# A graph layer's update phase: node groups regrouped from the front, two bias steps moved ahead

## The edit

Groups of four tiles now start at tile 0. Pair `g` is attended in step `g` for `g` from 0 to 23, always at a width of 512, and in the last step all eight heads of the last tile (53 nodes) are attended together in `attend_few`, from buffers loaded with 28 transfers once pair 22 is attended. The bias of the first layer, `b3 + u @ W3[384:448]`, is made in the setup phase. The bias of the values is added into `sums` and `tail_sums` by VectorE at the start of the edge phase, behind the first one-hot block and ahead of the edge loop. Both sets of constants are loaded in the setup and the node phase. In step 0 the order on TensorE is now first layer, `aggregate(1)`, `second_layer(0)`, `attend(0)`.

```diff
 setup_phase:
+                    sp.dma_start(w3u[:, :], a["W3"][3 * P:3 * P + 64, :]).then_inc(b3_in, 16)
+                    sp.dma_start(u_col[:, :], a["u"][0:1, :].rearrange("a k -> k a")).then_inc(b3_in, 16)
+                    sp.dma_start(c["b3"][:, :], a["b3"].rearrange("(k f) -> f k", f=P)).then_inc(b3_in, 16)
...
+                dve.wait_ge(b3_done, 1)
+                link(nc.vector.tensor_tensor(c["b3"][:, :], ps_b3[:, 0:FH // P], c["b3"][:, :], ALU.add))
...
+                for j in range(FH // P):
+                    last = nc.tensor.matmul(ps_b3[:, j:j + 1], w3u[:, j * P:(j + 1) * P], u_col[:, :], start=True, stop=True)
+                last.then_inc(b3_done, 1)
 edge_pass, VectorE:
+            def add_value_bias():
+                link = Chain(dve, sems["bias_step"], 0, 6)
...
             one_hot(0, 0, G)
+            if first:
+                add_value_bias()
 update_phase:
 def pair_place(g):
+    return g % PAIRS, g // FIN * WIDE
+def last_group_of(t):
+    return t // FIN * FIN + PAIRS - 1 if t < NT - 1 else NPAIR      # NPAIR = 24
 SyncE:
+                def load_few(j):
+                    n0 = (NT - 1) * P
+                    for h in (2 * j, 2 * j + 1):
+                        load_head(h, n0, LAST, few_a[:, h, :], few_b[:, h, :, :], few_in)
+                    sp.dma_start(few_tail[:, j, :], qT_d[2 * j * TW:(2 * j + 2) * TW, n0:N]).then_inc(few_in, 16)
...
                 load_xT(0)
                 load_pair(0)
                 load_xT(1)
+                load(0)
                 load_pair(1)
-                load(0)
                 load(1)
...
-                    for g in pairs_of(t):
-                        if g + 2 < NPAIR:
-                            sp.wait_ge(s["attended"], g + 1)
-                            load_pair(g + 2)
+                    if t + 2 < NPAIR:
+                        sp.wait_ge(s["attended"], t + 1)
+                        load_pair(t + 2)
+                    if t == NPAIR - 2:
+                        sp.wait_ge(s["attended"], t + 1)
+                        for j in range(PAIRS):
+                            load_few(j)
 TensorE:
+                def attend_few():
+                    pe.wait_ge(s["few_made"], 1)
+                    pe.wait_ge(s["yT_ready"], NPAIR - 1)
+                    for j in range(PAIRS):
+                        to = ps_a[0][:, j * LAST:(j + 1) * LAST]
+                        nc.tensor.matmul(to, c["tail_sums"][:, j, :], few_tail[:, j, :], start=True, stop=False, skip_group_check=True)
+                        for b in range(FB):
+                            for k in range(2):
+                                last = nc.tensor.matmul(to[k * TW:k * TW + VW, :], c["sums"][:, b, 2 * j + k, :], few_b[:, 2 * j + k, b, :],
+                                                        start=False, stop=(b == FB - 1), skip_group_check=True)
+                    last.then_inc(s["attended"], 1)
...
-                for j in range(FH // P):
-                    last = nc.tensor.matmul(ps_s[:, j:j + 1], w3u[:, j * P:(j + 1) * P], u_col[:, :], ...)
-                last.then_inc(s["b3_done"], 1)
                 aggregate(0)
...
-                    for g in pairs_of(t):
-                        attend(g)
-                        if g < PAIRS - 1:
-                            turn_y(g)
+                        aggregate(1)
+                        second_layer(0)
+                        attend(0)
+                    else:
+                        if t < NPAIR:
+                            attend(t)
+                        else:
+                            attend_few()
 ScalarE, step 23:
+                    if t == NPAIR - 1:
+                        spread_few()          # waits for the 28 transfers
 VectorE, step 23:
+                    if t + 1 == NPAIR:
+                        few_heads()           # waits for spread_few
 VectorE, ahead of the steps: the four steps of the value bias and the addition into b3 are gone
```

More of the change, by code:

```diff
@@ L162, in setup_phase @@
         ps_hi = l.ps("ps_hi", [P, 512])
+        ps_b3 = l.ps("ps_b3", [P, 512])
+        w3u = l.sb("w3u", [64, FH])
+        u_col = l.sb("u_col", [64, 1])
+        b3_in = l.sem("b3_in")
+        b3_done = l.sem("b3_done")
         dst_in = l.sem("dst_in")
@@ L184, in _ @@
                 sp.dma_start(c["w1b"][:, :], a["W1"][D:D + ED, :]).then_inc(src_in, 16)
+                with nc.allow_non_contiguous_dma(reason="a column of the global features and a bias"):
+                    sp.dma_start(w3u[:, :], a["W3"][3 * P:3 * P + 64, :]).then_inc(b3_in, 16)
+                    sp.dma_start(u_col[:, :], a["u"][0:1, :].rearrange("a k -> k a")).then_inc(b3_in, 16)
+                    sp.dma_start(c["b3"][:, :], a["b3"].rearrange("(k f) -> f k", f=P)).then_inc(b3_in, 16)
                 sp.wait_ge(src_in, 48)
@@ L352, in _ @@
                 sp.dma_start(sharp[:, 0:H], rows(a["temperature"], P, H)).then_inc(weights_in, 16)
+                sp.dma_start(c["bv_all"][:, :], rows(a["bqkv"], P, D, 2 * D)).then_inc(weights_in, 16)
                 def store_qT(t, n, p, r):
@@ L853, in count @@
                     nc.vector.tensor_reduce(hot_sum[p][:, :, :], hot[p][:, :, 0:n, :].rearrange("e l u w -> e l w u"), X, ALU.add).then_inc(hot_summed, 1)
+            def add_value_bias():
+                link = Chain(dve, sems["bias_step"], 0, 6)
+                by_head = c["bv_all"][:, :].rearrange("f (h e) -> f h e", h=H)
+                half = FB // 2
+                for k in range(2):
+                    blocks = window[k][:, :].rearrange("f (b h e) -> f b h e", b=half, h=H)
+                    last = nc.vector.tensor_tensor(blocks, by_head.unsqueeze(1).to_broadcast([P, half, H, HD]),
+                                                   c["sums"][:, k * half:(k + 1) * half, :, 0:1].to_broadcast([P, half, H, HD]), ALU.mult)
+                    link(last)
+                for k in range(2):
+                    blocks = window[k][:, :].rearrange("f (b h e) -> f b h e", b=half, h=H)
+                    values = c["sums"][:, k * half:(k + 1) * half, :, 1:VW]
+                    last = nc.vector.tensor_tensor(values, values, blocks, ALU.add)
+                link(last)
+                for k in range(2):
+                    at = k * TW
+                    last = nc.vector.tensor_tensor(window[0][at:at + TW, 0:P].rearrange("f (j e) -> f j e", e=HD),
+                                                   c["bv_all"][at:at + TW, :].rearrange("f (j k e) -> f j k e", k=2, e=HD)[:, :, k, :],
+                                                   c["tail_sums"][at:at + TW, :, at:at + 1].to_broadcast([TW, H // 2, HD]), ALU.mult)
+                    link(last)
+                for k in range(2):
+                    at = k * TW
+                    last = nc.vector.tensor_tensor(c["tail_sums"][at:at + TW, :, at + 1:at + VW], c["tail_sums"][at:at + TW, :, at + 1:at + VW],
+                                                   window[0][at:at + TW, 0:P].rearrange("f (j e) -> f j e", e=HD), ALU.add)
+                link(last)
+                link.end()
             one_hot(0, 0, G)
+            if first:
+                add_value_bias()
             def body(q, i, p, n):
@@ L960 @@
 WIDE = FIN * P
+NPAIR = NT - 1
+assert NPAIR % FIN == 0 and PAIRS == FIN
 def pair_place(g):
[L965 to L985, removed]
+    return g % PAIRS, g // FIN * WIDE
+def last_group_of(t):
+    return t // FIN * FIN + PAIRS - 1 if t < NT - 1 else NPAIR
 def update_phase(nc, m, c, a, d, w):
     with Memory(nc, "u_") as l:
-        w2, w3, w3u, u_col, w4, wproj, gate_w = (w[k] for k in ("w2", "w3", "w3u", "u_col", "w4", "wproj", "gate_w"))
-        b2, b3, bv_all, b4_all, gamma_all, shift_all = (w[k] for k in ("b2", "b3", "bv_all", "b4_all", "gamma_all", "shift_all"))
+        w2, w3, w4, wproj, gate_w = (w[k] for k in ("w2", "w3", "w4", "wproj", "gate_w"))
+        b2, b3, b4_all, gamma_all, shift_all = w["b2"], c["b3"], w["b4_all"], w["gamma_all"], w["shift_all"]
         bproj_all, beta_all, gate_b_all = (w[k] for k in ("bproj_all", "beta_all", "gate_b_all"))
@@ L999, in update_phase @@
         tail = [l.sb(f"tail{p}", [P, WIDE]) for p in range(2)]
+        few_a = head_a[0][:, 0:H * LAST].rearrange("f (h n) -> f h n", h=H)
+        few_b = head_b[0][:, :, :].rearrange("f b n -> f (b n)")[:, 0:H * FB * LAST].rearrange("f (h b n) -> f h b n", h=H, b=FB)
+        few_tail = tail[0][:, 0:PAIRS * LAST].rearrange("f (j n) -> f j n", j=PAIRS)
         yT = [l.sb(f"yT{p}", [P, WIDE]) for p in range(2)]
@@ L1043, in update_phase @@
         tail_in = [l.sem(f"tail_in{p}") for p in range(2)]
+        few_in = l.sem("few_in")
         stored = [l.sem(f"stored{b}") for b in range(FIN)]
@@ L1093, in load_xT, with load_head @@
                     sp.dma_start(xT[p][:, :, 0:r], d["xT"][t * P:(t + 1) * P, :].rearrange("k (c n) -> k c n", c=2)[:, :, 0:r]).then_inc(xT_in[p], 16)
```

(101 more changed lines are left out.)

69 lines of the change are left out of this document (20 added, 49 removed).

## The computation

```python
xn = layernorm(x)
# messages along the edges, averaged per node
e   = relu(concat(xn[src], edge_attr) @ W1 + b1) @ W2 + b2
agg = segment_sum(e, dst) / max(count(dst), 1)
h   = relu(concat(xn, agg, u[0]) @ W3 + b3) @ W4 + b4      # u[0]: one row for all nodes
gnn = layernorm(h + xn) * gamma + beta
# attention in second-order form, 8 heads of 32
q, k, v = split(xn @ Wqkv.T + bqkv)
qn, kn  = scaled unit vectors of q and k
v1      = concat(1, v) / N
y   = 0.5 * (qn x qn) . sum_n(kn x kn x v1) + s2 * qn . sum_n(kn x v1) + s4 * sum_n(v1)
mix = (y[1:] / y[0]) @ Wproj.T + bproj
x   = x + gnn + mix
x   = x + moe(layernorm(x))                                 # 16 experts, top 2
```

## Baseline

| what | value |
|---|---|
| median of 3 runs | 1742.52 us (1740.9 to 1744.05) |
| profiled execution, its span | 1741.43 us, 1739.6 us |
| busy PE, DVE, ACT, POOL over the span | 88%, 62%, 37%, 33% |
| edge phase: first gather, last addition into `acc` | 321.98 us, 857.58 us |
| update phase: first matmul, first matmul of its last first layer | 862.81 us, 1315 us |
| busy PE in 860 to 880, 880 to 900, 900 to 920 | 12.85, 13.60, 7.72 us of 20 |
| granted TensorE clock in the same | 0.67, 0.50, 0.67 |
| bytes moved in the same | 94, 104, 126 GB/s |
| busy PE and clock in 1000 to 1100 | 98.12 us of 100, 1.00 |
| bias of the values on VectorE (L1559 to L1570) | 869.10 to 872.81 us |
| step 0's `attend` at a width of 128, matmuls of L1189 | 1.92 us a pair, at the lower clock |
| step 1's `attend` at a width of 512, matmuls of L1189 | 3.63 us a pair |

### Profiler output for the unedited kernel

One profiled execution on the slowest core, in us unless ns is written; L12 is line 12 of the kernel. 1 busy time (PEld: TensorE's weight loads), 2 busy tenths in 40 slices (PEclk: granted clock), 3 DMA queues, 4 the chain that ended last, 5 costly groups with the idle time before them and its releaser, 6 DMA issues. The chain is left out here.

```text
span 1739.6 us, 26512 instructions
## 1 busy us (share of the span) xinstructions
PE 1532.6 (88%) x7494; PEld 894.3 (51%) x7495; DVE 1079.5 (62%) x2170; ACT 643.0 (37%) x1227; POOL 578.7 (33%) x643
## 2 busy tenths in 40 slices
PE   4899999679999999999759999999997089999686
PEld 2344443223333333333346777777775089999632
DVE  5888887246666666666535777787776534444266
ACT  1222332334444444444324554545452022333232
POOL 3000000477777777777300001010101511111274
PEclk9999999689999999999869999999998589999955
DMA  2233221698888888888455667676651388222154
GB/s 93 70 91 93 84 90 57 206 300 267 256 266 262 263 262 263 259 261 254 133 115 116 147 157 161 156 161 158 154 138 60 113 266 279 69 72 70 58 150 133
DMA packets 161526, 285.37 MB, mean 164 GB/s; under 512 B 25127, under 2 KB 98204, under 8 KB 161452
## 3 DMA queue, kind: packets, MB, share of 16 engines
q1 hardware_dynamic: 109596, 143.96, 29.9%
q0 software_dynamic: 42640, 132.14, 24.0%
q10 hardware_dynamic: 9216, 8.39, 1.6%
HBM read 238.71 MB, written 45.69 MB: 163 GB/s over the span
## 5 line engine op out<-in xcount | busy, mean ns | idle before, releaser
L767 POOL DMA_INDIRECT e_hid<-proj_kept,n_src x416 | 397.5, 956 | 412.0 <-issue 407.4
L782 PE MATMUL e_ps_h<-n_w1b,e_attr 128*128 128x512 f32 x832 | 391.7, 613 | 28.4 <-DMA e_attr<-in_attrT 19.6
L864 DVE TENSOR_TENSOR e_hid<-e_ps_h,e_hid 128x1024 f32<-128x1024 f32 x207 | 251.0, 1222 | 155.4 <-PE e_ps_h L782 126.7
L896 ACT ACTIVATE e_hid<-e_hid 128x1024 f32<-128x1024 f32 x207 | 218.8, 1057 | 296.4 <-DVE e_hid L864 294.6
L782 PEld LDWEIGHTS e_ps_h<-n_w1b,e_attr 128*128 128x128 f32 x832 | 150.6, 192 | 272.5 <-issue 188.5
L1656 POOL DMA_INDIRECT rows_kept<-u_z,u_row x50 | 50.0, 1000 | 444.4 <-DVE u_row L1546 413.9
L1922 ACT ACTIVATE m_hT<-m_ps_h,w_b 128x128 f32<-128x128 f32 x256 | 73.1, 368 | 197.7 <-PE m_ps_h L1883 197.7
L1437 DVE TENSOR_TENSOR u_head_b<-u_head_a,u_head_b 128x2048 f32<-128x2048 f32 (+2 forms) x56 | 112.5, 2015 | 38.8 <-ACT u_head_b L1324 38.8
L1153 PE MATMUL u_ps_h<-u_xT,v_w 128*128 128x128 f32 (+1 forms) x800 | 125.7, 281 | 6.5 <-issue 5.6
L1883 PEld LDWEIGHTS m_ps_h<-m_zT,m_w_tile 128*128 128x128 f32 x1024 | 125.9, 194 | 4.9 <-DVE m_zT L1950 1.7
L1883 PE MATMUL m_ps_h<-m_zT,m_w_tile 128*128 128x128 f32 x1024 | 126.6, 277 | 1.0 <-DVE m_zT L1950 1.0
(11 more groups left out here) (304 smaller groups left out, 1974.4 us busy)
## 6 DMA issues: line engine op xcount, KB each, us to landing
e_attr<-in_attrT SPq DMA_DIRECT2D x34, 768.0 KB, 6.5
u_head_b<-qT_kept SPq DMA_DIRECT2D x80, 256.0 KB
w_w<-in_ew SPq DMA_DIRECT2D x32, 512.0 KB, 6.0
u_head_a<-qT_kept SPq DMA_DIRECT2D x40, 256.0 KB
m_z<-rows_kept ACTq DMA_DIRECT2D x64, 128.0 KB, 2.1
outs_kept<-m_y POOLq DMA_DIRECT2D x64, 128.0 KB, 2.2
e_hid<-proj_kept,n_src POOLq DMA_INDIRECT x416, 4.1
proj_kept<-a_proj SPq DMA_DIRECT2D x24, 256.0 KB, 2.0
```

The costliest lines, as they stand in the source:

```text
L767: nc.gpsimd.indirect_dma_start(out=hid[slot][0:r, lane, :], out_offset=None, in_=d["proj"][:, :], in_offset=bass.IndirectOffsetOnAxis(ap=c ...
L782: last = nc.tensor.matmul(ps_h[j][0:r, lane % 2, :], attr[p][:, at:at + r], w1b[:, :], start=True, stop=True)
L864: last = nc.vector.tensor_tensor(hid[slot][:, 2 * j:2 * j + 2, :], ps_h[j][:, :, :], hid[slot][:, 2 * j:2 * j + 2, :], ALU.add)
L896: last = nc.scalar.activation(hid[slot][:, 2 * j:2 * j + 2, :], hid[slot][:, 2 * j:2 * j + 2, :], ACT.Relu)
```

## Forecast, written ahead of the run

TensorE waits at the update phase's start and is nearly full from step 2, so a late start moves the end one for one. From 1742.52 us, 22 less 3.5, about 19 us, gives 1723 us, between 1715 and 1733.

## On the chip

Run time went down by 1.5%.

The changed kernel takes 1713.78 us in the median of 4 runs (1710.87 to 1722.65); the kernel before took 1743.28 us beside it. The ratio is 0.9846, with a 95% interval of 0.9819 to 0.9873. That is 29.5 us less by the medians and some 27 us by the ratio, where 19 were forecast. The 1713.78 us lie 1.2 us under the forecast range of 1715 to 1733 us; the ratio, set on the 1742.52 us from which the forecast started, gives 1715.7 us, at the range's lower end.

A forecast was written before the change was run, and what follows sets the result against it.

The forecast's parts named there:

- the 19 that were forecast: Whole kernel: 22 us gained at the start of the update phase less 3.5 us of costs, about 19 us.
- The 22 us said of the start: Start of update phase: pair 0 ready near 884, step 0 ending near 891, step 2 starting near 911 instead of 933 us.
- the readiness of pair 1: Start of update phase: pair 1, loaded behind pair 0, is ready near 900 us, and step 2 starts near 911.
- The bias matmuls, 3.57 us, counted as removed: Start of update phase, TensorE: 3.57 us of bias matmuls ahead of everything are removed, inside the 22 us.
- the first layer's earlier start: Start of update phase, TensorE: without the bias matmuls the first layer starts near 866 instead of 869.3 us.
- The 3.5 us of costs: Added: 0.5 us in the setup, some 3 us for the last step's narrow matmuls and 28 transfers, nothing at the edge phase.
- the last tile's heads: Last step, TensorE: 36 narrow matmul groups replace one wide pair, at most 4 times 1.92 us against 3.63.
- as was feared: Step 23: the 28 small transfers may hold ScalarE; with the last step's narrow matmuls, together some 3 us.
- The path to a slower time: Step 23: 28 transfers take over 35 us, ScalarE holds norms and turned pair 20 us or more; 1747 us; slower: 0.04.

## Afterwards

### Why the prediction was right in direction and 8 to 10 us short

The main cause of the measured gain is the grouping. With the buffers kept 32 bytes past a multiple of 256, where they lay before, the changed kernel took 1721.58 against 1740.34 us: 18.8 us less (ratio 0.9887, 0.9871 to 0.9904), close to the 19 that were forecast, and the grouping alone brought 17.4 of it (1722.60 against 1739.97 us). What the forecast had no term for is the address of the buffers, which the change moved onto the multiple: it is worth some 8 us more, 1721.58 against 1713.78 us. What is left of the 29.5 us, 2.9, lies between two timings of the kernel before (1743.28 and 1740.34 us).

- **The grouping.** With the new groups alone, both bias steps left in the update phase, the kernel took 1722.60 us against 1739.97 us: 17 us less by the medians and 16 by the ratio (0.9908). With the buffers of both kernels on multiples of 256 bytes it was 1713.69 against 1735.44 us, 22 us less. The forecast had the mechanism: step 0 went through four narrow pairs one after the other and then waited for a wide pair that had been asked for only when the third was done. Letting two pieces of step 0 pass that late pair, with the old groups, already brought 0.27%: step 2 started 64.5 us after VectorE's first instruction of the phase, not 70.7. The rest is put down to the chain of narrow pairs and the late request themselves. No run takes these two apart, nor the new order of step 0 from the new groups, nor the granted clock, which rose with them (0.50 before, 0.83 after in 880 to 900 us).

- **The 22 us said of the start.** From that first instruction to step 2 the kernel before took 70.7 us and the changed one 46.9, 23.9 us less. The size was near, but not all for the reasons given: with the changed kernel's buffers 32 bytes off, it is 51.2 us, so 19.5 us belong to the change and some 4 us to the address. The step that was mis-sized in the start is the readiness of pair 1. The forecast had it loaded behind pair 0, which was to be asked for from 863 us, and ready near 900 us. In the changed kernel pair 0 was asked for from 857.89 us, pair 1 from 865.81 us, and pair 1 was ready at 892 us. Step 0 ended near 891 us, as forecast, but step 1 then had little to wait for, and step 2 started at 907.61 instead of 911 us (1.7 us of that because the phase began earlier).

- **The bias matmuls, 3.57 us, counted as removed.** With the old groups they are worth it in the trace: with the constants moved and the buffers aligned the start takes 67.1 us, with the buffers aligned alone 70.9. In the times of these two kernels it does not show (1731.53 and 1735.44 us, with ratios to the kernel before of 0.9960 and 0.9969 whose intervals overlap). With the new groups and aligned buffers step 0 ends when the second head of pair 1 has landed, near 887.6 us either way. Putting the matmuls back cost 0.9 us of start (47.8 against 46.9), none of it in step 0, and nothing that the times show (1713.69 against 1713.78 us). So there the first layer's earlier start, which the forecast named first, is not what step 2 waited for.

- **The 3.5 us of costs.** Some 1.3 to 3.2 us of them came, and the address hid them. Compared at the same address, the steps from step 2 on are 1.3 to 1.4 us longer with the new groups off the multiple of 256 (388.9 and 389.0 against 387.6 us), and 2.0 to 3.2 us longer on it (383.6 and 384.8 against 381.6). One part was not named: three more pairs go at a width of 512 instead of 437, 4.6 us of attending against 3.9 or 4.0. Of those that were named, the last tile's heads took TensorE 3.3 us instead of 3.9 for the last wide pair. Its 28 transfers, issued from 1257.78 to 1273 us, did hold ScalarE, as was feared, but for 4.3 us, and TensorE waited 0.84 us for it. Setup ended 1.2 us later, and the node phase had absorbed it by its end (its last turns start at 309.65 us before, 309.59 after). The path to a slower time (over 20 us of hold) was far off.

- **What was missing.** With `w3u` and `u_col` gone from the memory ahead of the update phase's buffers, these moved from 32 bytes past a multiple of 256 onto one. The 2,048-byte packets that bring the heads then take 147 ns in the median instead of 160. ScalarE, which has to wait for a pair's heads 12 to 17 times over the steps off the multiple and 6 to 9 times on it, waits 3 to 4 us in all instead of 10 to 13. An unused tensor of 224 bytes a partition, alone, made the kernel before 0.31% faster (1735.44 against 1740.34 us) with 381.6 us of steps instead of 387.6; one of 32 bytes made the changed kernel slower by about 8 us (1721.58 against 1713.78 us), with 389.0 us of steps instead of 383.6. No row of the kernel before shows this by itself.

- **Luck.** That the forecast's 19 us are so near the 18.8 us of the change at the old address owes something to two errors that cancel there: the start was put 2.5 us too high (22 against 19.5) and the costs 2.1 us too high (3.5 against 1.4).

What stays open: whether the bias steps, by themselves, bring anything beside the new groups when the buffers are off the multiple. There the start was 51.2 us without them and 54.3 with them, but the times of 1721.58 and 1722.60 us have ratios (0.9887 and 0.9908) whose intervals overlap, and each start is one execution's. Open too is which alignment is needed, since only 0 and 32 bytes past a multiple of 256 were run, and why the packets are slower off it.

The Trainium skill, "DMA: Bandwidth & Descriptors", section "How a descriptor splits into AXI transactions", says that a transaction must start on a 256-byte boundary, so that a descriptor which starts off one begins with a transaction from the boundary below it. By that rule 2,048 bytes that start 32 past a boundary would be nine transactions instead of eight (an estimate from the page). The traces agree in direction (160 against 147 ns, 9%). Their size does not settle it: nine for eight would be 12%, but in the page's beats of 32 bytes the same rule gives 65 for 64, under 2% (estimates from the page). The page speaks of bytes that are fetched, and does not say that the rule holds for the side in the core's own memory, which is the only one that was moved here.

### What to carry to other kernels

Where a group is drawn small at the front so that work can start early, look at what the next, full-sized group waits for: if the full one is loaded at once, it may be ready as soon as the small ones are through (here pair 0 was multiplied by 880.4 us, the four small pairs only attended by 897). When a change adds or removes small tensors, compare the addresses of the buffers that lie behind them before you credit the change with the time; an unused tensor of a few bytes behind the weights, in the kernel before and in the one after, tells the two apart. And count a removed piece only if what ends the stage after the change still stands behind that piece.

### What the runs showed of the hardware that was not expected

Transfers of 2,048-byte rows into buffers 32 bytes past a multiple of 256 took 159 to 161 ns a packet in the median in four kernels, and 147 to 153 ns in the four with aligned buffers. It matters here because a step loads about 1.8 MB of such rows (seven transfers of 256 KB) in 17 us, and the engine that waits for the last of them holds the others.
